# Routed stage of a five-stage kernel: the variance of a tile taken one turn later, beside the next tile's centering

## The edit

On TensorE the variance products move from behind the second expert layer to the head of the turn, and take tile `t - 1` instead of tile `t`. ScalarE takes the root of tile `t - 1` first in its turn, then reads the input products, and squares tile `t` behind that. VectorE writes `xn` of tile `t - 1` first in its turn. GpSimd and the DMA queue are as before.

```diff
             def _(pe):
                 def step(t, k):
-                    n, i, a, b, o = t, t - 2, t - 3, t - 4, t - 5
+                    n, p, i, a, b, o = t, t - 1, t - 2, t - 3, t - 4, t - 5
+                    if exists(p, NT):
+                        pe_variance_parts(pe, G, Q, L, p)
                     if exists(n, NT):
                         pe_center(pe, G, S, L, n, k)
...
-                    if exists(n, NT):
-                        pe_variance_parts(pe, G, Q, L, n)
                     if exists(o, NT):
...
                 def step(t, k):
-                    n, i, a, b = t, t - 2, t - 3, t - 4
-                    if exists(n, NT):
-                        act_square_high(act, Q, L, n, bank=k)
+                    n, p, i, a, b = t, t - 1, t - 2, t - 3, t - 4
+                    if exists(p, NT):
+                        act_rstd(act, L, p)
                     if exists(i, NT):
                         at_least(act, a_made, 2 * (i - 1))
                         for par in range(2):
                             act.wait_ge(in_made, 2 * i + par + 1)
                             act.activation(h0[:, k, par, :], pm[par][:, 0:COLS], ACT.Relu,
                                            bias=vec[:, 0:1]).then_inc(in_done, 1)
+                    if exists(n, NT):
+                        act_square_high(act, Q, L, n, bank=k)
                     if exists(b, NT):
...
-                    if exists(n, NT):
-                        act_rstd(act, L, n)
...
                 def step(t, k):
-                    n, a, o = t, t - 3, t - 5
+                    n, p, a, o = t, t - 1, t - 3, t - 5
+                    if exists(p, NT):
+                        dve.wait_ge(L.rstd_ready, p + 1)
+                        at_least(dve, in_made, 2 * (p - 1))
+                        dve.tensor_tensor(xn[:, 1 - k, :], L.centered_banks[1 - k][:, 0:COLS], L.rstd[:, :],
+                                          ALU.mult).then_inc(L.norm_done, 1)
                     if exists(a, NT):
...
-                    if exists(n, NT):
-                        dve.wait_ge(L.rstd_ready, n + 1)
-                        at_least(dve, in_made, 2 * (n - 1))
-                        dve.tensor_tensor(xn[:, k, :], L.centered_banks[k][:, 0:COLS], L.rstd[:, :],
-                                          ALU.mult).then_inc(L.norm_done, 1)
                     if exists(o, NT):
```

## The computation

```python
h = h + _L0_ffn_ref(_layernorm(h, axis=-1), ...)

def _layernorm(x, axis=-1, eps=1e-05):
    m = jnp.mean(x, axis=axis, keepdims=True)
    v = jnp.var(x, axis=axis, keepdims=True)
    return (x - m) / jnp.sqrt(v + eps)

def _L0_ffn_ref(x, route_id, Wi, bi, Wr, br, Ws, bs, Wo, bo):
...
    h = jax.nn.relu(flat @ Wi.T + bi)
    for l in range(n_layers):          # 2 layers
        shared = (jnp.einsum('nd,shd->snh', h, Ws[l]) + bs[l][:, None, :]).mean(axis=0)
        routed = jnp.zeros_like(h)
        for e in range(n_experts):
            ye = h @ Wr[l, e].T + br[l, e]
            routed = routed + jnp.where((route == e)[:, None], ye, 0.0)
        h = jax.nn.relu(shared + routed + h)
    out = h @ Wo.T + bo
```

## The kernel as it stood

| | |
|---|---|
| time, median of 3 runs | 1552.22 us (1552.11 to 1552.92) |
| the profiled execution: its own time, its span | 1553.97 us, 1552.2 us |
| granted TensorE clock, mean of the span | 0.942 of full speed |
| TensorE matmul, weight load | busy 1279.9 us (82%), 695.8 us (45%) |
| VectorE, ScalarE, GpSimd | busy 1015.6 us (65%), 893.8 us (58%), 442.6 us (29%) |
| the `xn` writes of the routed stage | 32, starting from 923.0 to 1089.6 us |
| of the stage, 940 to 1000 us | TensorE busy 59.61 us, ScalarE 43.77, GpSimd 27.85, VectorE 25.57 |

### One profiled run, no edit

One profiled execution on the slowest core, in us unless ns is written; L12 is line 12 of the kernel. 1 busy time (PEld: TensorE's weight loads), 2 busy tenths in 40 slices (PEclk: granted clock), 3 DMA queues, 4 the chain that ended last, 5 costly groups with the idle time before them and its releaser, 6 DMA issues. The chain is left out here.

```text
span 1552.2 us, 28476 instructions
## 1 busy us (share of the span) xinstructions
PE 1279.9 (82%) x9060; PEld 695.8 (45%) x9060; DVE 1015.6 (65%) x3300; ACT 893.8 (58%) x1625; POOL 442.6 (29%) x429
## 2 busy tenths in 40 slices
PE   1100857789979899978999969999799969999998
PEld 0100623364458344434666644444366634444443
DVE  6563389639942988865888834444366658888885
ACT  1333587727721677767888837777444335555554
POOL 7775777000000000002000024444355332223230
PEclk9999968899989999987999979999899969999999
DMA  2231611040011000011000001111000000000000
GB/s 70 50 65 25 160 35 31 6 121 15 1 39 55 1 2 1 1 40 46 2 2 2 2 11 45 48 48 49 19 1 0 0 1 22 28 21 28 21 27 28
DMA packets 59653, 45.45 MB, mean 29 GB/s; under 512 B 14468, under 2 KB 52529, under 8 KB 59414
## 3 DMA queue, kind: packets, MB, share of 16 engines
q1 hardware_dynamic: 53142, 37.42, 8.3%
q0 software_dynamic: 6400, 6.57, 2.5%
HBM read 27.21 MB, written 6.86 MB: 22 GB/s over the span
## 5 line engine op out<-in xcount | busy, mean ns | idle before, releaser
L484 POOL DMA_INDIRECT t_rows<-in_item_emb_dram,t_ids x200 | 196.5, 982 | 72.8 <-issue 59.7
L964 ACT ACTIVATE f_g<-f_pf,gelu_b 128x400 f32<-128x400 f32 x256 | 131.5, 595 | 21.1 <-PE f_pf L897 21.1
L1842 ACT ACTIVATE x_hm<-x_pf,x_b 128x512 f32<-128x512 f32 x100 | 68.8, 688 | 109.3 <-PE x_pf L1763 108.7
L546 ACT ACTIVATE region<-t_rows,t_shift,t_guess 100x64 f32<-100x64 f32 x256 | 87.2, 484 | 68.6 <-DVE t_shift L536 68.6
L1165 POOL TENSOR_TENSOR a_wbase<-a_wbase,ident 128x128 f32<-128x128 f32 x2 | 0.9, 450 | 433.7 <-DMA a_wbase<-in_r_base_dram 433.7
L897 PE MATMUL f_pf<-f_z,d1c 64*64 64x400 f32 x1024 | 104.9, 526 | 9.8 <-ACT f_z L972 9.8
L726 PE MATMUL f_pf<-toep,region 101*64 101x200 f32 (+1 forms) x512 | 55.6, 364 | 67.4 <-PEq L580 59.9
L1035 DVE BATCH_NORM_STATS2 f_stats<-conv_out 100x6 f32<-100x64 f32 x512 | 108.6, 220 | 0.1
L936 PE MATMUL f_pv<-f_g,d2c 128*64 128x400 f32 x512 | 104.0, 528 | 0.0
L1763 PE MATMUL x_pf<-x_xn,x_w1c 64*128 64x512 f32 x400 | 101.2, 625 | 0.0
L1770 PE MATMUL x_po<-x_hm,x_w 128*64 128x512 f32 x400 | 95.6, 599 | 0.1
(11 more groups left out here) (275 smaller groups left out, 3287.2 us busy)
## 6 DMA issues: line engine op xcount, KB each, us to landing
toep<-lag_kernels SPq DMA_DIRECT2D x48, 314.1 KB
out_dram<-x_outs SPq DMA_DIRECT2D x25, 256.0 KB, 2.0
r_wa<-expert_w SPq DMA_DIRECT2D x64, 64.5 KB, 1.8
r_wb<-expert_w SPq DMA_DIRECT2D x64, 64.5 KB, 1.8
t_rows<-in_item_emb_dram,t_ids POOLq DMA_INDIRECT x200, 2.4
expert_w<-in_r_w_dram SPq DMA_DIRECT2D x1, 2193.0 KB, 8.0
t_rows<-t_rows SPq DMA_DIRECT2D x56, 25.0 KB
toep<-rise SPq DMA_DIRECT2D x48, 3.1 KB
```

Of the source, the lines that this page charges most:

```text
L484: pool.indirect_dma_start(self.rows[:, slot, q * HID:(q + 1) * HID], None, G.dram["item_emb"], bass.IndirectOffsetOnAxis(ap=self.ids[:, i: ...
L546: act.activation(G.bp[0:NJ, par * HID:(par + 1) * HID, b], self.rows[0:NJ, slot, cols + g * HID:cols + (g + 1) * HID], ACT.Identity, bias= ...
L964: act.activation(g[:, n % 2, 2 * ck + par, :], pf[2 * ck + par][:, 0:COLS], ACT.Gelu, bias=G.gelu_b[:, layer, ck:ck + 1]).then_inc(gelu_do ...
L1842: act.activation(hm[:, 0, ck, :], pf[0][ck % 2][:, :], ACT.Relu, bias=b1[:, ck:ck + 1]).then_inc(relu0, 1)
```

## On the chip

About level: a run takes 0.20% more time than it did.

The changed kernel took 1555.88 us (median of 10 runs, 1554.16 to 1558.19), the kernel before 1552.36 us (10 runs, 1551.2 to 1554.84). The ratio is 1.0020 with an interval of 1.0011 to 1.0030: slower by about 3.5 us, beyond the measurement's noise.

A forecast was written before the change was run, and what follows sets the result against it. The prediction took TensorE to set the pace of the full turns. It took 27 x 0.20 = 5.4 us from 1552.2 us, with little from filling and draining, and forecast 1547.0 us, range 1542.5 to 1553.0.

The forecast's parts named there:

- TensorE sets the pace of a full turn: Full turns of the routed stage: TensorE is busy for 60.00 of 60 us, ScalarE for 43.76; a turn lasts 5.51 us.
- 0.20 us a turn would be won at the second layer: Second expert layer's weight load, full turns: 0.20 us of the 0.27 us idle gap gained, 5.4 us over 27 turns.
- the squares held the readout up: ScalarE, full turns: squares delay reading the input products; with squares behind it, readout follows the products sooner than 0.97 us.
- the new loop fits into a full turn: Variance, centering, input products, readout, squares, hand-over and subtraction together take 5.32 us, just below the turn's 5.51 us.
- Little from filling and draining: First and last turns of the routed stage: little change, with no size given, beside the 5.4 us from 27 full turns.
- The named way to a slower kernel: Full turns: subtraction no longer hidden, loop 5.7 us, 27 x 0.2 us lost, 1557.6 us; slower by over 0.2%: chance 0.12.

## Afterwards

### Why the prediction was wrong

**Why the time is what it is.** The kernel became 3.5 us slower since, while the stage fills, ScalarE squares a tile only after it has waited for and read the input products of another. The subtraction and the variance wait for those squares, and TensorE has too little else to do then: one filling turn grew from 4.17 to 6.47 us, the next from 4.69 to 6.11 us, a later one became 0.48 us shorter, and the stage from 188.8 to 192.2 us. This order of ScalarE in the first six turns, put alone into the kernel before, made its stage 192.6 us and the time 1557.93 us against 1553.35 us. Taken out of the changed kernel, it left a stage of 189.1 us and a time of 1554.2 us, which can't be told from the 1553.35 us of the kernel before (ratio 1.0005, 0.9996 to 1.0013).

**That TensorE sets the pace of a full turn** was right: the turn was 5.51 us before and after, so putting the variance products beside the centering products neither lengthened nor shortened it. The Trainium skill, "Perfetto Trace Analysis", section "Identifying the Most-Contended Engine", warns that TensorE's busy share is no good measure of how near it is to its limit, because matmuls are pipelined. That is right as a caution, and here the share of 60.00 of 60 us did not settle whether the readout held TensorE up; with half of the readout left out the turn still took 5.51 us, and that did. No run changed TensorE's own work, so that it sets the pace is shown by exclusion: the change moved the squares and the root, the short readout cut the third suspect, and the turn stayed at 5.51 us in both.

**That 0.20 us a turn would be won at the second layer** was the step that failed first. The prediction took 0.27 us of idle time ahead of a weight load, ended by the readout, for time lost by TensorE. It was idle time of weight loading, while the first layer's matmuls were still under way. With the readout 0.34 us shorter, the idle time disappeared and the load came sooner, but the product behind it started 2.32 us after the input products before the change, after it and with the short readout. The gain of 27 x 0.20 = 5.4 us was not there: 25 of these turns together became 0.17 us shorter. Only turn 5, the last of the filling, gained by the forecast way: its matmul had an idle time of 0.39 us of its own, ended by the readout, and the turn went from 6.10 to 5.62 us. The same Trainium skill page, section "Optimization Strategy", advises to find the gaps on the engine and the semaphore that ends them; here that must be done on the products' own lines, for the gap on the loads' lines was worth nothing.

**That the squares held the readout up** was wrong for the full turns too. With the squares gone from in front of it the readout started 0.98 us after the input products, where it had started 0.97 us after them: it waited for the products themselves, although the profile of before showed no idle time of ScalarE ahead of it. The squares had ended at about the time at which the products did. The readout has little slack, about 0.2 us by my estimate: with the root and the squares both ahead of it in every turn of the changed kernel it started at 1.57 us, the turn went to 6.00 us, and the time to 1568.43 us against 1553.35 us.

**That the new loop fits into a full turn** was right and sized too long. The loop, from one variance over centering, readout and squares to the end of the next tile's subtraction, was put at 5.32 us; measured (1000.21 to 1004.12 + 1.03) it is 4.94 us, so it is done 0.57 us before TensorE makes the next variance at 1005.72. Most of the difference is variance and centering, put at 1.2 us and measured at 0.93 us.

**"Little from filling and draining"** was put at nothing without a reason, and it was the step that decided the sign. Draining changed by 0.12 us, filling by 3.39 us. The named way to a slower kernel, that the subtraction is no longer hidden, was the right mechanism in the wrong turns: it was priced for the 27 full turns, where TensorE has 5.5 us of work to cover it, and not for the few that have less. Its price, 1557.6 us, lies near the measured time by chance. In turn 2 the chain from centering over squares and subtraction to the next variance is the turn: it grew by 2.31 us and the turn by 2.30 us. With more products in the turn less of it shows: 1.42 us in turn 3 and 0.16 us in turn 4. All of it could be read before: the six filling turns stood in the trace at 4.1 to 6.1 us each, with TensorE idle in the first three, and what the new order puts ahead of the squares, 1.71 us of input products at the lower clock and 1.08 us of readout, stood there as well.

### What to carry to other kernels

In a pipelined loop (each engine works on several tiles in a turn, each at another step), cost a new order twice: for the full turns by the engine that is busy, and for the first turns by the longest chain, since the busy engine has no other work there. The orders may differ: the turns that fill can keep the order that is shortest from end to end. Take a gap on the weight loads for a loss only if the matmul behind it also starts late; compare its start with that of a group one or two ahead, across two kernels.

### What the runs showed of the hardware

An idle time ahead of a weight load, put down to another engine, can cost nothing: 0.27 us of it vanished, and the product still started 2.32 us after the input products. Idle time on the product's own line did cost: with 0.22 us there the turn took 6.00 us and not 5.51 us. Not expected either: in the filling the granted clock was 0.52 from 917.5 to 934.0 us, and the same four input product instructions took 1.71 us there against 0.94 us at full clock. The new order so puts the squares further back in that stretch than at full clock: 3.51 us after the centering in turn 2 and 2.46 us in turn 4, where they stood at 1.22 and 1.18 us before. How much of the 3.4 us is the clock's was not measured on its own: turn 4 grew only from 4.91 to 5.07 us, but it also has more products to cover the chain.
